# Expert feed-forward, attention, expert feed-forward: constant matrices written on the chip, two sums on another engine, and a new order of work

**Profiler page.** How to read it: one execution, slowest core, us unless ns; L and a number is a source line. 1 busy time by engine, 2 the same in 40 slices (tenths; PEclk the granted TensorE clock), 3 DMA queues, 4 the chain that set the end, 5 groups by cost and what they waited for, 6 DMA issues and landing times.

```text
span 106.2 us, 3123 instructions; the slowest of 8 cores (103.8 to 106.2 us)
## 1 busy us (share of the span) xinstructions
PE 98.0 (92%) x1226; PEld 79.9 (75%) x1226; DVE 75.7 (71%) x206; ACT 65.7 (62%) x125; POOL 46.1 (43%) x93
## 2 busy tenths in 40 slices
PE   5989973999999999989989999999999999999991
PEld 2367953999999975776757575756785999999990
DVE  5556399554848579999999979788723573776951
ACT  5165961796590271696666895978998932696200
POOL 7514751459799121232723444271458483220000
PEclk9999999999999999999999999999999999999999
DMA  2899998400000000000000000000000000000101
GB/s 66 165 218 280 317 162 182 99 9 0 0 3 6 0 0 6 3 0 6 0 0 6 0 6 0 6 0 3 0 6 0 0 6 0 0 0 0 49 6 49
DMA packets 2558, 4.42 MB, mean 42 GB/s; under 512 B 368, under 2 KB 1520, under 8 KB 2416
## 3 DMA queue, kind: packets, MB, share of 16 engines
q1 hardware_dynamic: 2544, 4.22, 16.9%
HBM read 3.96 MB, written 0.26 MB: 40 GB/s over the span
## 4 chain that ended last, share of the span: by engine, by line
PE 69%; DMA 12%; DVE 7%; ACT 4%; SPq 4%; issue 2%; POOL 0%; POOLq 0%
PE ps L351 19%; PE ps L383 15%; DMA c_downs<-in_downs 12%; PE ps L570 9%; PE ps L459 4%; DVE neg_max L1380 4%; PE ps L508 4%; PE ps L342 3%; PE ps L394 3%; PE ps L608 2%; PE ps L469 2%; PE ps L580 2%; ACT probs_a L1067 1%; PE ps L321 1%; PE ps L311 1%
## 5 line engine op out<-in xcount | busy, mean ns | idle before, releaser
L351 PE MATMUL ps<-xf_parts,up_parts 128*128 128x256 f32 x216 | 30.3, 289 | 0.2 <-POOL up_parts L842 0.2
L351 PEld LDWEIGHTS ps<-xf_parts,up_parts 128*128 128x128 f32 x216 | 27.0, 189 | 0.8 <-POOL up_parts L842 0.7
L383 PE MATMUL ps<-c_downs,hid 128*128 128x128 f32 x144 | 18.1, 275 | 1.8 <-DMA c_downs<-in_downs 1.8
L383 PEld LDWEIGHTS ps<-c_downs,hid 128*128 128x128 f32 x144 | 17.1, 192 | 2.1 <-DVE product L1305 2.0
L1380 DVE TENSOR_REDUCE neg_max<-ps 128x2 f32<-128x768 f32 (+1 forms) x16 | 16.7, 1085 | 1.5 <-PE ps L469 1.3
L852 POOL TENSOR_TENSOR hid<-product,spread 128x512 f32<-128x512 f32 x10 | 12.7, 1284 | 10.3 <-ACT spread L1033 10.0
L1067 ACT ACTIVATE probs_b<-ps 128x1024 f32<-128x1024 f32 (+1 forms) x16 | 14.1, 921 | 2.6 <-PE ps L508 2.5
L1305 DVE TENSOR_TENSOR product<-ps,act 128x512 f32<-128x512 f32 x16 | 10.8, 686 | 3.0 <-PE ps L351 2.7
L1041 ACT ACTIVATE act<-ps 128x512 f32<-128x512 f32 (+1 forms) x20 | 10.6, 561 | 1.7 <-PE ps L351 1.6
L459 PE MATMUL ps<-stacked 32*128 32x256 f32 (+1 forms) x96 | 9.4, 315 | 1.0 <-DVE neg_max L1380 0.3
L508 PE MATMUL ps<-q_less,stacked 32*128 32x256 f32 (+1 forms) x96 | 9.4, 305 | 0.4
(11 more groups left out here) (116 smaller groups left out, 174.0 us busy)
## 6 DMA issues: line engine op xcount, KB each, us to landing
c_rows<-in_rows SPq DMA_DIRECT2D x1, 1026.0 KB, 16.4
probs_b<-in_w_up SPq DMA_DIRECT2D x4, 256.0 KB, 5.5
c_downs<-in_downs SPq DMA_DIRECT2D x1, 576.0 KB, 12.3
c_late<-in_late SPq DMA_DIRECT2D x1, 512.0 KB, 14.0
c_selectors<-in_selectors SPq DMA_DIRECT2D x1, 320.0 KB, 9.4
x_all<-in_x SPq DMA_DIRECT2D x2, 128.0 KB, 5.0
probs_b<-in_w_up SPq DMA_DIRECT2D x1, 128.0 KB, 3.7
out<-x_all SPq DMA_DIRECT2D x1, 128.0 KB, 1.9
```

Source lines behind the costliest of these rows:

```text
L351: last = mm(bank[:, i * HALF:(i + 1) * HALF], up_parts[a][:, ch, side, :], xf_parts[n][:, b, :], start=(e == 0), stop=(e == len(UP_TERMS) ...
L383: last = mm(out, hid[:, k % HID_SLOTS, j * HALF + i * P:j * HALF + (i + 1) * P], c["w_down"][:, UNITS[u][j], :], start=first, stop=(u == N ...
```

**Timings so far.**

- median of 3 runs: 106.72 us (106.51 to 111.84)
- profiled execution, its own time: 107.95 us
- span of its slowest core (others 103.8 to 105.1): 106.2 us
- busy: TensorE: 98.0 us (92%)
- busy: VectorE: 75.7 us (71%)
- busy: ScalarE: 65.7 us (62%)
- busy: GpSimd: 46.1 us (43%)
- TensorE's granted clock: 1.00 of full speed in every slice
- DMA: 4.42 MB, nearly all in the first 23 us

**Reference program.**

```python
def _layernorm(x, axis=-1, eps=1e-05):
    m = jnp.mean(x, axis=axis, keepdims=True)
    v = jnp.var(x, axis=axis, keepdims=True)
    return (x - m) / jnp.sqrt(v + eps)

def _L0_attn_ref(x, Wq, bq, Wk, bk, Wv, bv, Wo, bo):    # 16 heads of 8, s = 512
    q_mat = split_heads(x @ Wq.T + bq)
    k_mat = split_heads(x @ Wv.T + bv)
    v_mat = split_heads(x @ Wk.T + bk)
    q_mat, k_mat = _xpos_rotate(q_mat, k_mat)
    scores = jnp.einsum('bhqd,bhkd->bhqk', q_mat, k_mat) / math.sqrt(DH * NUM_HEADS)
    scores = jnp.where(causal[None, None], scores, -jnp.inf)
    weights = jax.nn.softmax(scores, axis=-1)
    inter = jnp.einsum('bhqk,bhkd->bhqd', weights, v_mat)
    inter = inter.transpose(0, 2, 1, 3).reshape(b, s, DIM)
    return inter @ Wo.T + bo

def _L0_ffn_ref(x, Wg, W1, W2, Ws1, Ws2):               # 16 experts of 64, top 2, and a shared one
    xf = x.reshape(-1, D)
    scores = jax.nn.softmax(xf @ Wg.T, axis=-1)
    wk, idx = jax.lax.top_k(scores, K)
    cw = jnp.sum(jax.nn.one_hot(idx, E, dtype=xf.dtype) * wk[..., None], axis=1)
    h = _gated_mlp_act(jnp.einsum('td,edh->teh', xf, W1))   # u * silu(g)
    z = jnp.einsum('te,teh,ehd->td', cw, h, W2)
    ys = _gated_mlp_act(xf @ Ws1) @ Ws2
    return (z + ys).reshape(x_shape)

x = L0_attn_x                                           # (8, 512, 128)
x = x + 0.5 * _L0_ffn_ref(_layernorm(x), Wg, W1, W2, Ws1, Ws2)
x = x + _L0_attn_ref(_layernorm(x), Wq, bq, Wk, bk, Wv, bv, Wo, bo)
x = x + 0.5 * _L0_ffn_ref(_layernorm(x), Wg, W1, W2, Ws1, Ws2)
```

**Modification.** The pack `selectors` is no longer transferred. `ident_bf` is copied from the float32 identity by ScalarE; `sel` is written by ScalarE out of `expert_rows`, which VectorE reduces from the identity; `mask_bf` is written by GpSimd. The steps `add_rotated(1)` and `low(1)` (attention's second half) are done by GpSimd, no longer by VectorE. The lists of all engines are in another order and the PSUM banks of most TensorE steps are others; the number of `keep_warm` (15) and `fill` (11) matmuls is as before. The diff, cut where only more lines of such lists follow:

```diff
--- before.py
+++ after.py
@@ -63,7 +63,6 @@
 E_WIDTH = [[HALF + P], [2 * HALF, HALF + P]]
 
 PACKS = {"first": (F32, [("wg", NE), ("rank", HT * NE)]),
-         "selectors": (BF16, [("ident_bf", P), ("sel", NPAIR * P), ("mask_bf", P)]),
          "downs": (F32, [("w_down", NCH * D)]),
          "late": (F32, [(n, D) for n in ("wq", "wqs", "wk", "wks", "wv", "wo", "b_v", "b_o")]),
...
-        c["sel"] = c["sel"].rearrange("p (c f) -> p c f", f=P)
+        c["sel"] = sb("sel", [P, NPAIR, P], BF16)[:]
+        c["ident_bf"] = sb("ident_bf", [P, P], BF16)[:]
+        c["mask_bf"] = sb("mask_bf", [P, P], BF16)[:]
...
+        expert_rows = kept[:, NF - 1, 0, :]
...
-                    wait(s_sel, 16)
+                    wait(s_ident_bf, 1)
...
                 bank = claim(bank, "spread", n, u)
+                if n == 0 and u == 1:
+                    wait(s_sel, 1)
...
-                wait(s_sel, 16)
+                wait(s_sel, 1)
+                wait(s_ident_bf, 1)
+                wait(s_causal, 2)
...
@@ -612,174 +619,178 @@
             features(0, bank=0)
             keep_warm(1, bank=1)
             keep_warm(1, bank=1)
+            keep_warm(1, bank=1)
             logits(0, bank=1)
-            gate_up(0, 0, bank=2)
-            other_up(0, 0, bank=0)
-            keep_warm(1, bank=3)
-            keep_warm(1, bank=3)
-            gate_up(0, 1, bank=3)
-            other_up(0, 1, bank=1)
-            gate_up(0, 2, bank=4)
-            other_up(0, 2, bank=5)
-            gate_up(0, 3, bank=6)
-            other_up(0, 3, bank=7)
-            gate_up(0, 4, bank=2)
-            weights_t(0, bank=3)
-            other_up(0, 4, bank=4)
-            spread_weights(0, 1, bank=3)
-            ffn_down(0, 0, bank=0)
-            spread_weights(0, 2, bank=1)
+            keep_warm(1, bank=2)
+            turned_mask(bank=2)
+            gate_up(0, 0, bank=0)
+            other_up(0, 0, bank=3)
+            gate_up(0, 1, bank=4)
+            gate_up(0, 2, bank=5)
+            other_up(0, 1, bank=6)
+            gate_up(0, 3, bank=7)
+            other_up(0, 2, bank=4)
+            weights_t(0, bank=5)
+            other_up(0, 3, bank=0)
+            spread_weights(0, 1, bank=1)
+            spread_weights(0, 2, bank=3)
+            spread_weights(0, 3, bank=5)
+            gate_up(0, 4, bank=6)
+            other_up(0, 4, bank=7)
+            ffn_down(0, 0, bank=1)
             features(1, bank=6)
-            spread_weights(0, 3, bank=2)
             ffn_down(0, 1)
-            turned_mask(bank=1)
-            logits(1, bank=3)
-            spread_weights(0, 4, bank=7)
-            gate_up(1, 0, bank=4)
+            logits(1, bank=4)
+            spread_weights(0, 4, bank=2)
+            gate_up(1, 0, bank=3)
+            other_up(1, 0, bank=6)
+            gate_up(1, 1, bank=0)
             ffn_down(0, 2)
-            gate_up(1, 1, bank=1)
-            other_up(1, 0, bank=2)
+            gate_up(1, 2, bank=5)
             ffn_down(0, 3)
             ffn_down(0, 4)
-            gate_up(1, 2, bank=3)
             gate_up(1, 3, bank=4)
-            weights_t(1, bank=5)
             other_up(1, 1, bank=0)
-            other_up(1, 2, bank=1)
+            weights_t(1, bank=1)
             ffn_down(1, 0, bank=5)
-            spread_weights(1, 1, bank=0)
-            spread_weights(1, 2, bank=2)
-            gate_up(1, 4, bank=3)
-            spread_weights(1, 3, bank=0)
+            gate_up(1, 4, bank=2)
+            spread_weights(1, 1, bank=3)
+            other_up(1, 2, bank=4)
+            spread_weights(1, 2, bank=0)
             features(2, bank=1)
-            spread_weights(1, 4, bank=6)
-            other_up(1, 3, bank=4)
-            other_up(1, 4, bank=2)
-            queries(0, bank=7)
-            keys_in(0, bank=4)
+            spread_weights(1, 3, bank=3)
+            other_up(1, 3, bank=6)
+            queries(0, bank=2)
+            other_up(1, 4, bank=4)
+            spread_weights(1, 4, bank=3)
+            keys_in(0, bank=0)
...
+            less_maximum(0, 0, bank=2)
+            fill(1, bank=4)
+            keys_in(1, bank=4)
+            two_max((0, 2, 0, 0), (0, 2, 1, 0), banks=(6, 0))
+            scores(0, 0, 0, 0, bank=2)
+            values_in(1, bank=5)
+            fill(1, bank=4)
+            less_maximum(0, 1, bank=4)
+            scores(0, 0, 0, 1, bank=2)
+            max_scores(0, 3, 1, 0, bank=6)
+            fill(1, bank=4)
+            fill(1, bank=4)
+            max_and_scores((0, 3, 0, 0), (0, 1, 0, 1), banks=(0, 2))
+            scores(0, 1, 0, 0, bank=6)
+            values(0, 0, 0, bank=4)
...
-            sp.dma_start(packs["selectors"][:], t["selectors"]).then_inc(s_sel, 16)
             sp.dma_start(packs["downs"][:], t["downs"]).then_inc(s_downs, 16)
             sp.dma_start(packs["late"][:], t["late"]).then_inc(s_late, 16)
...
+            def causal_mask():
+                nc.gpsimd.memset(c["mask_bf"], 0.0).then_inc(s_causal, 1)
+                pool.wait_ge(s_causal, 1)
+                nc.gpsimd.affine_select(out=c["mask_bf"], in_=c["mask_bf"], compare_op=ALU.is_ge, fill=BIG, base=0,
+                                        pattern=[[-1, P]], channel_multiplier=1).then_inc(s_causal, 1)
...
+            def add_rotated(h):
+                pool.wait_ge(s_rot, 5 * h + 4)
+                if h:
+                    pool.wait_ge(s_hi, h)
+                    pool.wait_ge(s_lo, h)
+                nc.gpsimd.tensor_tensor(rotated[:], rot_a[:], rot_b[:], ALU.add).then_inc(s_rot, 1)
+
+            def low(h):
+                pool.wait_ge(s_hi, h + 1)
+                nc.gpsimd.tensor_tensor(halves[h][:, 1], rotated[:], halves[h][:, 0].bitcast(F32), ALU.subtract).then_inc(s_lo, 1)
...
             nc.gpsimd.memset(table_in[:], 0.0).then_inc(s_table, 1)
             nc.gpsimd.memset(minus_half[:], -0.5).then_inc(s_exponent, 1)
             identity()
+            ones_rows()
+            clear_selections()
             pad_weights()
-            clear_selections()
-            ones_rows()
             zero_values(0)
+            zero_maxima(0)
+            causal_mask()
             inverse_root(0)
             up_low(1)
-            ones_values(0)
             up_low(3)
             up_low(4)
+            ones_values(0)
             inverse_root(1)
+            weighted(0, 2)
+            zero_values(1)
+            weighted(0, 4)
+            head_columns()
+            route_weights(1)
+            inverse_root(2)
             fill_selections()
-            weighted(0, 2)
-            weighted(0, 4)
-            route_weights(1)
-            zero_values(1)
-            inverse_root(2)
-            head_columns()
+            ones_values(1)
             weighted(1, 1)
-            ones_values(1)
+            zero_maxima(1)
             weighted(1, 2)
             weighted(1, 3)
             weighted(1, 4)
-            zero_maxima(0)
+            bias_out(0)
             inverse_root(3)
             maxima_parts(0, 0)
             maxima_parts(0, 1)
-            keep(0, 0, 1)
+            add_rotated(1)
             keep(0, 0, 0)
             maxima_parts(0, 2)
+            keep(0, 0, 1)
+            low(1)
...
-            bias_out(0)
             keep(1, 0, 0)
+            maxima_parts(1, 2)
             keep(1, 0, 1)
-            maxima_parts(1, 2)
+            inverse_root(4)
+            keep(1, 1, 0)
             keep(1, 1, 1)
-            keep(1, 1, 0)
-            inverse_root(4)
             maxima_parts(1, 3)
+            keep(1, 2, 0)
             keep(1, 2, 1)
-            keep(1, 2, 0)
+            keep(1, 3, 0)
+            keep(1, 3, 1)
             route_weights(2)
-            keep(1, 3, 1)
-            keep(1, 3, 0)
-            bias_out(1)
             weighted(2, 1)
+            inverse_root(5)
             weighted(2, 2)
             weighted(2, 3)
-            inverse_root(5)
             weighted(2, 4)
 
 
@@ -1000,6 +1030,15 @@
                 chunks = slice(UNITS[u][0], UNITS[u][-1] + 1)
                 sc.wait_ge(s_up[u], 16)
                 nc.scalar.copy(up_parts[0][:, chunks], up_whole[:, chunks]).then_inc(s_up_hi, 1)
+
+            def selectors():
+                sc.wait_ge(s_expert_rows, 1)
+                nc.scalar.copy(c["sel"].rearrange("p c (h f) -> p (c h) f", f=HID),
+                               expert_rows.unsqueeze(2).broadcast_to([P, NE, HID])).then_inc(s_sel, 1)
...
             sc.wait_ge(s_table, 1)
             nc.scalar.activation(table_out[:], table_in[:], ACT.Exp)
+            identity_copy()
+            selectors()
             up_high(0)
             feature_copy(0)
             feature_high(0)
@@ -1087,98 +1128,98 @@
             up_high(2)
             gate_exp(0)
             up_high(3)
-            up_high(4)
             gate(0, 0)
             gate(0, 1)
             gate(0, 2)
+            up_high(4)
...
             v.memset(warm, 0.0).then_inc(s_warm, 1)
-            strip_identities()
+            expert_columns()
```

(269 more changed lines are left out.)

76 lines of the change are left out of this document (5 added, 71 removed).

**Predicted.** TensorE, busy 98 of 106.2 us, was taken as the bound, with gains only where it waits or another engine sets its pace. Sum: 106.7 - 1.7 (start) - 0.7 (attention) - 0.1 (orders) + 0.2 = 104.4 us, range 103.2 to 106.4.

**Outcome.** The kernel now needs 0.54% less time.

The changed kernel took 106.48 us (median of 22 runs) against 107.16 us for the kernel before: a ratio of 0.9946, 95% interval 0.9927 to 0.9965. That is 0.6 us faster, where 2.3 us were forecast. The profiled execution took 106.12 us; its slowest span is 104.4 us.

A forecast was written before the change was run, and what follows sets the result against it.

The forecast's parts named there:

- The start: At the first down product: without the selectors' 320 KB ahead, the 1.75 us wait for down weights goes; 1.7 us off.
- The 0.2 us that the forecast added: Before the first products: GpSimd clears and masks ahead of the first inverse root, VectorE's strip identities come later; 0.2 us lost.
- The two means counted together: At the start: downs landing 1.0 to 1.9 us earlier plus 0.8 us of TensorE work put ahead remove one 1.75 us wait.
- Attention: Around 46 to 58 us: moving one sum and one lower part relieves VectorE of 1.4 us; 0.7 us counted.
- Orders and banks: Other orders in the last 20 us, where TensorE is full, and in attention: counted as 0.1 us gained.
- The strongest way to slower: GpSimd's slower operations queue behind its masks, second half's rows 2.5 us late, start's gain half lost: 108.5 us; over 2% slower 0.07.

**Why the prediction was wrong.**

The main cause of the measured 0.6 us is a shorter tail among the eight cores, not a shorter program. The time is that of the slowest core. At full clock the fastest core took 103.7 us both before and after, but in the kernel before 19 of 62 core spans were 105.0 us or more, and in the changed kernel, in other runs, 4 of 168. The tail was mainly the wait for the down weights, which landed 13.4 to 17.4 us into the span, on some cores after TensorE came to them at 15.2 us. In two traced executions of the old order with the transfer, five cores at full clock waited 0.7 to 1.8 us for them and spanned 104.7 to 106.2 us; the seven that did not wait spanned 103.7 to 104.2 us. Writing the constants on the chip in the old order gave a ratio of 0.988 to the kernel before (interval 0.979 to 0.997); the new order with the transfer put back gave 0.989 (0.982 to 0.996).

**The start, forecast at 1.7 us.** The mechanism was right, the size was not: it gave the slowest core about the whole measured 0.6 us. Without the 320 KB ahead of them the down weights landed at 16.1 us at the latest in the traced execution instead of 17.4, 1.3 us earlier and within the 1.0 to 1.9 us that had been estimated. The profile page shows the slowest core of one execution, which itself took 107.95 us against a median of 106.72. Its wait of 1.75 us was taken off the median as if every core and every run had it. In that same execution five of the eight cores listed no wait for the down weights of 0.2 us or more, one 0.4 and one 0.7 us. TensorE was busy 27.1 of 27.3 us from its first up product to the first row selection on a core that did not wait, so there was nothing to take off there: the fastest core reached that selection at 34.56 us before and 34.49 after. The 0.2 us that the forecast added for later work ahead of the first products does not show in these two times either.

**The two means counted together.** The forecast let the earlier landing and the 0.8 us of work put ahead of the product secure one wait. That was right in kind: each of the two alone gave a gain, and the two gains do not add up. With the transfer put back no core waited for the down weights in the traced execution, but they landed by 16.0 us in it; whether both means together are safer than one is not shown. What spread was left there came from the up weights, which held two cores back by 0.7 to 1.0 us.

**Attention, forecast at 0.7 us.** This step failed; the changed kernel gained 0.05 us between the row selections. The forecast said that the rows of the second half would come no earlier and still counted half of VectorE's relief of 1.4 us. That VectorE has less to do helps only if what it does next, the copy of those rows, can begin earlier. The copy began 13.77 us after the first row selection before, 13.72 in the changed kernel, and 13.71 when only the two sums were moved to GpSimd in the kernel before. In the changed kernel the rows follow GpSimd's lower parts, which are ready at 12.64 us where VectorE had them at 12.71, so VectorE stands still for 1.32 us. With that move alone the lower parts were ready at 12.30 us, and VectorE's busy time between the two selections fell by 1.13 us (11.94 to 10.81), the stretch by only 0.26 (12.85 to 12.59), with 0.19 us lost behind it; there VectorE stood still for 0.94 us until TensorE's list came to the scores of the last maxima. GpSimd took 1.27 us for each of the two operations that took VectorE 0.69. The Trainium skill, GPSIMD Engine Reference, section 2.1 Instruction dispatch, says that GpSimd's two operands share one SBUF read port while VectorE has two; the durations here agree in direction, 1.27 against 0.69 us.

**Orders and banks, forecast at 0.1 us.** With the sums put back on VectorE in the changed kernel, its orders and banks need 13.61 us between the selections, against 12.85 in the old plan with the same division of labour. The new plan takes banks for the second selection that VectorE's last maxima of the first half must free, where the old plan let those maxima run beneath the selection. So in the changed kernel the move is worth 0.8 us, and the plan costs 0.8 us: together 0.05 us. From the second selection to the last matmul the changed kernel is 0.15 us longer on every core. That comes from the new orders and banks: it stays with the transfer put back (54.16 to 54.21 us) and with the sums back on VectorE (54.16 to 54.20), and is absent with the constants alone in the old order (53.99 to 54.03). Which of the orders does it was not tried.

**The strongest way to slower** (GpSimd's operations queue and the rows come 2.5 us late) did not happen: the second selection kept its distance of 12.8 us from the first. TensorE's list was not what held it there: without the 11 fill matmuls the stretch was 13.0 us on the cores at full clock.

**What to carry to other kernels.**

Before a wait is taken off the time of a program on several cores, read it on every core: a wait of the slowest core in one execution is worth at most the distance to the next core, and the fastest core shows what the program itself needs. Time taken off a busy engine counts only if what it does next is already there; ask what ends its idle time afterwards. It can be the engine that took over the work, or an engine that was only just in time before. A new bank plan and a move between engines have to be judged together, since one can spend what the other saves.

**What the runs showed of the hardware.**

The same 576 KB transfer of the same program, issued at 5.1 us, took 8.3 to 12.3 us to land on the eight cores of one execution.

Without 11 matmuls whose results nobody reads (about 0.2 us of TensorE each) the changed kernel took 121.0 to 123.9 us in six runs, with 29 of 48 cores at a mean granted clock below 0.9. With them, on another occasion, one of 22 runs had such cores (two of eight, 117.9 us); the changed kernel with its fills was not run beside the one without. In the traced execution without them, TensorE of core 5 had been fully busy at the full clock from 20 to 34 us and busy 3.66 of the next 4 us. Its granted clock was 0.50, the level of 1.2 GHz, from 40 to 41 us, 1.00 again from 44 to 46, and 0.50 from 48 to 80 us. Core 1, with the same program and the same 3.66 of 4 us, kept 1.00 throughout. The Trainium skill, TensorE: Matmul & The Clock Gate, Part 1: The HAM clock gate (the "warmup" mystery), says that the default is the throttled state and that activity releases the throttle. The traces agree in part: the fall came after a stretch with less matmul work, and the stretch from 34 to 48 us with the fills (busy 13.55 of 14.00 us on core 4) kept 1.00, but core 1 kept it too with 12.77 of 14.00.
